# A graph and expert kernel: the last expert group over 128 columns, and the last three node tiles normalised and stored one by one

**Trace summary.** How to read it: one execution, slowest core, us unless ns; L and a number is a source line. 1 busy time by engine, 2 the same in 40 slices (tenths; PEclk the granted TensorE clock), 3 DMA queues, 4 the chain that set the end, 5 groups by cost and what they waited for, 6 DMA issues and landing times.

```text
span 775.1 us, 14523 instructions
## 1 busy us (share of the span) xinstructions
PE 710.9 (92%) x4571; PEld 661.7 (85%) x4571; DVE 500.4 (65%) x1211; ACT 455.0 (59%) x916; POOL 488.8 (63%) x513
## 2 busy tenths in 40 slices
PE   1179899999999999999999999999999599999993
PEld 0179789999999998999999999999998499999993
DVE  5565667866766667666665766666641676766773
ACT  3465776676677657667666766766640764454450
POOL 5477777777777777777777777777720263353341
PEclk9999999999999999999999999999999699999997
DMA  8863333333333333333333333333325100000001
GB/s 259 287 198 101 104 106 105 103 96 103 103 103 99 103 103 106 103 103 103 103 102 103 103 103 103 104 103 101 103 62 197 57 1 25 27 14 27 27 14 34
DMA packets 38607, 75.57 MB, mean 97 GB/s; under 512 B 7966, under 2 KB 22766, under 8 KB 38538
## 3 DMA queue, kind: packets, MB, share of 16 engines
q0 software_dynamic: 19968, 54.55, 24.4%
q1 hardware_dynamic: 18058, 19.34, 7.7%
q10 hardware_dynamic: 512, 0.85, 0.4%
HBM read 68.30 MB, written 6.41 MB: 96 GB/s over the span
## 4 chain that ended last, share of the span: by engine, by line
PE 81%; DMA 6%; POOL 4%; issue 3%; DVE 3%; ACT 2%; ACTq 0%; SPq 0%; POOLq 0%; DVEq 0%
PE ps L1223 39%; PE ps L1201 22%; PE ps L1161 6%; PE ps L1163 6%; PE ps L1162 6%; DMA gath<-xn_d,idx_col 4%; POOL gath L439 3%; DMA x<-in_x_dram 2%; ACT xn L555 1%; PE ps L1232 1%; DVE lo L858 1%; ACT ring L590 0%; ACT hi L577 0%; DMA xn_d<-xn 0%; DVE sel L852 0%
## 5 line engine op out<-in xcount | busy, mean ns | idle before, releaser
L439 POOL DMA_INDIRECT gath<-xn_d,idx_col x416 | 411.1, 988 | 134.2 <-issue 115.2
L1223 PE MATMUL ps<-w,ring 128*128 128x256 f32 (+1 forms) x1600 | 367.4, 379 | 0.0
L1223 PEld LDWEIGHTS ps<-w,ring 128*128 128x128 f32 (+1 forms) x1600 | 294.3, 189 | 35.1
L577 ACT ACTIVATE hi<-gath,norm_col 128x256 fp32r<-128x256 f32 x416 | 190.5, 502 | 145.6 <-PE ps L1201 79.1
L1201 PE MATMUL ps<-sel,hi 128*128 128x176 f32 (+2 forms) x832 | 191.3, 312 | 23.1 <-DVE lo L858 15.3
L858 DVE SCALAR_TENSOR_TENSOR lo<-gath,norm_col,hi 128x256 fp32r<-128x256 f32 x416 | 184.5, 476 | 25.1 <-ACT hi L577 24.9
L1201 PE MATMUL ps<-sel,lo 128*128 128x176 f32 (+2 forms) x832 | 168.2, 284 | 0.0
L1201 PEld LDWEIGHTS ps<-sel,hi 128*128 128x128 f32 x832 | 137.3, 195 | 32.1 <-issue 15.3
L590 ACT ACTIVATE ring<-ps 128x896 f32 (+1 forms) x139 | 129.3, 930 | 18.3 <-issue 13.6
L852 DVE TENSOR_TENSOR sel<-iota,ps 128x816 fp32r<-128x816 f32 (+1 forms) x139 | 138.0, 993 | 0.7 <-issue 0.4
L868 DVE TENSOR_TENSOR ps<-ps,ring 128x32 f32<-128x32 f32 x138 | 29.8, 216 | 157.3 <-PE ps L1201 106.9
(11 more groups left out here) (152 smaller groups left out, 573.6 us busy)
## 6 DMA issues: line engine op xcount, KB each, us to landing
gath<-xn_d,idx_col POOLq DMA_INDIRECT x416, 2.8
w<-in_L_gnn_weight_dram SPq DMA_DIRECT2D x16, 256.0 KB, 5.5
w_all<-in_L_ffn_W_dram SPq DMA_DIRECT2D x8, 512.0 KB, 7.5
out_dram<-o SPq DMA_DIRECT2D x11, 256.0 KB, 2.1
x<-in_x_dram SPq DMA_DIRECT2D x2, 640.0 KB, 8.6
xn_d<-xn SPq DMA_DIRECT2D x2, 640.0 KB, 3.5
w_raw<-in_L_ffn_W_dram SPq DMA_DIRECT2D x2, 512.0 KB, 4.2
x<-in_x_dram SPq DMA_DIRECT2D x1, 768.0 KB, 8.4
```

Source lines behind the costliest of these rows:

```text
L439: nc.gpsimd.indirect_dma_start(out=gath[:, slot, :], out_offset=None, in_=xn_d, in_offset=bass.IndirectOffsetOnAxis(ap=idx_flat[:, j:j + 1 ...
L577: nc.scalar.activation(hi[:, j % (2 * GT), :], gath[:, j % (4 * GT), :], ACT.Copy, scale=norm_flat[:, j:j + 1]).then_inc(hi_ready, 1)
L1223: done = mm(bank[4 + t % 2][0:n, 0:D], agg[:, h, r, col:col + n], w[:, r, h, :], start=k == 0, stop=k == UNITS - 1)
```

**Timings so far.**

| | us |
|---|---|
| median of 3 runs | 774.53 |
| lowest and highest | 772.45, 774.81 |
| the profiled execution's own time | 776.99 |
| its span, first to last instruction | 775.1 |
| between the two | 1.9 |

**Computes.**

```python
x = x + gnn(layernorm(x), weight[16], edge_weight1, src, dst, edge_type_16)
x = x + ffn(layernorm(x)[None], Wr, br, W1, b1, W2, b2, gamma, beta)[0]

def gnn(h, weight, norm, src, dst, rel_type):
    transformed = jnp.einsum('ni,rio->rno', h, weight)
    msg = transformed[rel_type, src] * norm
    return jax.ops.segment_sum(msg, dst, num_segments=3125)

def ffn(x, Wr, br, W1, b1, W2, b2, gamma, beta):
    # the router works on the mean over all nodes, so all nodes share two of the 8 experts
    top_w, top_i = top_k(softmax(softmax(mean(x) @ Wr + br) * scale), 2)
    h = gelu(einsum('nd,edf->enf', x, W1) + b1)
    y = einsum('enf,efd->end', h, W2) + b2
    out = sum over the two chosen experts of softmax(top_w) * y
    return layer_norm(out + x) * gamma + beta
```

**Change tried.**

`ffn1`, `gelu_group` and `gelu_lo` get a width m. For group 12 it is 128 (P) in place of 256, so the zeros are left out on PE, ACT and DVE. The number of instructions is the same there. The end is written out tile by tile (k = 0 and 1 are the two tiles of group 11, k = 2 is the tile of group 12). DVE does `residual_last(k)` and `norm_last(k)` in turn, POOL `rstd_last(k)` once per tile, and SP stores group 11 in two transfers, each as soon as its tile is there. In `norm_last` the wait for `rstd3_ready` stands behind the first instruction. On POOL `add_beta(12)` moves ahead of the `rstd` of group 11.

```diff
--- before.py
+++ after.py
@@ -386,12 +386,16 @@
                 for b in range(2):
                     store_out(2 * i + b, b)
             store_out(NG - 3, 0)
-            store_out(NG - 2, 1)
-            sp.wait_ge(o_ready, NG)
+
+            for k in range(2):
+                first = (NG - 2) * TG - OFF + k * P
+                sp.wait_ge(o_ready, NG - 1 + k)
+                sp.dma_start(out[first:first + P, :], o[:, 1, k, :]).then_inc(out_written[1], 16)
+            sp.wait_ge(o_ready, NG + 1)
             sp.dma_start(out[N_NODES - LAST:N_NODES - LAST + full, :], o[0:full, 0, 0, :]).then_inc(out_written[0], 16)
             sp.dma_start(out[N_NODES - LAST + full:N_NODES, :], o[full:LAST, 0, 0, :]).then_inc(out_written[0], 16)
             sp.wait_ge(out_written[0], 16 * (NG // 2) + 48)
-            sp.wait_ge(out_written[1], 16 * (NG // 2))
+            sp.wait_ge(out_written[1], 16 * (NG // 2) + 16)
 
 
         @block.gpsimd
@@ -479,6 +483,13 @@
                 nc.gpsimd.tensor_tensor(cols, cols, b2c[:].unsqueeze(1).to_broadcast([P, n, D]), ALU.add
                                         ).then_inc(xlb_ready, 1)
 
+            def rstd_last(k):
+
+                gi, s = (NG - 2, k) if k < 2 else (NG - 1, 0)
+                pool.wait_ge(mv3_ready, NG - 1 + k)
+                rstd_pool(mv3[:, gi % 2, s:s + 1, 1], rstd3[:, gi * 2 + s:gi * 2 + s + 1], 1, minus_half[:, 0:1],
+                          rstd3_ready, base_steps + NG - 1 + k)
+
             def rstd_out(gi, b, n, step_at):
                 pool.wait_ge(mv3_ready, gi + 1)
                 rstd_pool(mv3[:, b, 0:n, 1], rstd3[:, bass.ds(gi * 2, n)], n, minus_half[:, 0:n],
@@ -521,8 +532,11 @@
             with pool.Fori(1, 5) as i:
                 step(2 * i + 1, 1)
                 step(2 * i + 2, 0)
-            step(11, 1)
-            step(12, 0)
+            add_b2(12, 1)
+            add_beta(11, 2)
+            add_beta(12, 1)
+            for k in range(3):
+                rstd_last(k)
 
 
         @block.scalar
@@ -679,19 +693,19 @@
                 half = slice(k * NF, k * NF + NF)
                 nc.scalar.activation(w2_hi[:, half, :], w2_raw[:, half, :], ACT.Copy).then_inc(w2hi_ready, 1)
 
-            def gelu_group(gi, b, first=False):
+            def gelu_group(gi, b, first=False, m=TG):
                 for u in range(NU):
                     act.wait_ge(ffn1_done, gi * NU + (u + 1))
                     act.wait_ge(glo_ready, gi * NU + (u + 1))
                     for v in range(2):
                         q = 2 * u + v
-                        last = nc.scalar.activation(g[:, u % 2, v, :], bank[u][:, v * TG:(v + 1) * TG], ACT.Gelu,
+                        last = nc.scalar.activation(g[:, u % 2, v, 0:m], bank[u][:, v * TG:v * TG + m], ACT.Gelu,
                                                     bias=b1s[:, q:q + 1])
                     last.then_inc(gelu_done, 1)
                     act.wait_ge(gelu_done, gi * NU + (NU + u + 1))
                     if u == 0:
                         act.wait_ge(ffn2_done, gi * 2)
-                    nc.scalar.activation(g_hi[:, b, 2 * u:2 * u + 2, :], g[:, u % 2, :, :], ACT.Copy
+                    nc.scalar.activation(g_hi[:, b, 2 * u:2 * u + 2, 0:m], g[:, u % 2, :, 0:m], ACT.Copy
                                          ).then_inc(ghi_ready, 1)
                     if first and u < TOP_K:
                         w2_high(u)
@@ -701,7 +715,7 @@
             with act.Fori(0, 5) as i:
                 gelu_group(2 * i + 2, 0)
                 gelu_group(2 * i + 3, 1)
-            gelu_group(12, 0)
+            gelu_group(12, 0, m=P)
 
 
         @block.vector
@@ -1079,10 +1093,10 @@
                 if k == 0:
                     w1_lo_part(1)
 
-            def gelu_lo(gi, b, u):
+            def gelu_lo(gi, b, u, m=TG):
                 dve.wait_ge(ghi_ready, gi * NU + (u + 1))
-                V.tensor_tensor(g_lo[:, b, 2 * u:2 * u + 2, :], g[:, u % 2, :, :],
-                                g_hi[:, b, 2 * u:2 * u + 2, :].bitcast(F32), ALU.subtract).then_inc(glo_ready, 1)
+                V.tensor_tensor(g_lo[:, b, 2 * u:2 * u + 2, 0:m], g[:, u % 2, :, 0:m],
+                                g_hi[:, b, 2 * u:2 * u + 2, 0:m].bitcast(F32), ALU.subtract).then_inc(glo_ready, 1)
 
             def residual(gi, b, n):
 
@@ -1145,10 +1159,46 @@
             with dve.Fori(1, 5) as i:
                 step(2 * i + 1, 1)
                 step(2 * i + 2, 0)
-            step(11, 1)
-            step(12, 0)
-
-            norm_out(12, 0, 1)
+
+
+            def residual_last(k):
+                gi, s = (NG - 2, k) if k < 2 else (NG - 1, 0)
+                b = gi % 2
+                if s == 0:
+                    dve.wait_ge(o_ready, gi - 1)
+                    dve.wait_ge(xlb_ready, gi + 1)
+                dve.wait_ge(ffn2_done, gi * 2 + s + 3)
+                V.tensor_tensor(z[:, b, s, :], bank[4 + s][:, 0:D], xl[:, gi * 2 + s, :], ALU.add).then_inc(z_ready, 1)
+                dve.wait_ge(z_ready, gi * 2 + s + 3)
+                V.bn_stats(stat[:, s, :], z[:, b, s, :]).then_inc(stat3_ready, 1)
+                dve.wait_ge(stat3_ready, gi * 2 + s + 1)
+                nop_waits(dve)
+                V.bn_aggr(mv3[:, b, s, :], stat[:, s, :]).then_inc(mv3_ready, 1)
+
+            def norm_last(k):
+                gi, s = (NG - 2, k) if k < 2 else (NG - 1, 0)
+                b = gi % 2
+                dve.wait_ge(mv3_ready, NG - 1 + k)
+                V.scalar_tensor_tensor(out=z[:, b, s, :], in0=z[:, b, s, :], scalar=mv3[:, b, s, 0:1],
+                                       in1=gamma[:], op0=ALU.subtract, op1=ALU.mult).then_inc(zg_ready, 1)
+                dve.wait_ge(rstd3_ready, NG - 1 + k)
+                dve.wait_ge(xb_ready, gi + 1)
+                dve.wait_ge(out_written[b], gi * 8 - 8 if b else gi * 8 + 16)
+                dve.wait_ge(zg_ready, gi * 2 + s + 1)
+                V.scalar_tensor_tensor(out=o[:, b, s, :], in0=z[:, b, s, :], scalar=rstd3[:, gi * 2 + s:gi * 2 + s + 1],
+                                       in1=x[:, gi * 2 + s, :], op0=ALU.mult, op1=ALU.add).then_inc(o_ready, 1)
+
+            gelu_lo(12, 0, 0, m=P)
+            gelu_lo(12, 0, 1, m=P)
+            norm_out(10, 0, 2)
+            gelu_lo(12, 0, 2, m=P)
+            gelu_lo(12, 0, 3, m=P)
+            residual_last(0)
+            norm_last(0)
+            residual_last(1)
+            norm_last(1)
+            residual_last(2)
+            norm_last(2)
 
         @block.tensor
         def _(pe):
@@ -1290,7 +1340,7 @@
             last.then_inc(logits_ready, 1)
             pe.wait_ge(wts_ready, TOP_K)
             mm(bank[5][:, 16:16 + TOP_K], ones[0:1, :], rt[:, 15, 0:TOP_K], start=True, stop=True).then_inc(wcol_ps, 1)
-            def ffn1(gi, b):
+            def ffn1(gi, b, m=TG):
                 pe.wait_ge(xslo_ready, gi + 1)
                 for u in range(NU):
                     if isinstance(gi, int) and gi == 0:
@@ -1300,8 +1350,8 @@
                         k, f = divmod(2 * u + v, NF)
                         for kh in range(KH):
                             cols = slice(f * P, (f + 1) * P)
-                            last = split_product(bank[u][:, v * TG:(v + 1) * TG], w1_hi[:, k, kh, cols],
-                                                 w1_lo[:, k, kh, cols], xs_hi[:, b, kh, :], xs_lo[:, b, kh, :],
+                            last = split_product(bank[u][:, v * TG:v * TG + m], w1_hi[:, k, kh, cols],
+                                                 w1_lo[:, k, kh, cols], xs_hi[:, b, kh, 0:m], xs_lo[:, b, kh, 0:m],
                                                  kh == 0, kh == KH - 1)
                     last.then_inc(ffn1_done, 1)
 
@@ -1329,7 +1379,7 @@
                 ffn2(2 * i + 1, 1, 2)
                 ffn1(2 * i + 3, 1)
                 ffn2(2 * i + 2, 0, 2)
-            ffn1(12, 0)
+            ffn1(12, 0, m=P)
             ffn2(11, 1, 2)
             ffn2(12, 0, 1)
```

**Estimate beforehand.** The prediction took POOL's last work plus 9.07 us to its DRAIN's end as the bound. DVE's sums at 755.95, 758.75 and 761.55 bring POOL's end 1.88 us earlier: 774.53 - 1.9 = 772.6 us, range 770.9 to 774.5.

**Effect.** Run time stayed within half a per cent, down by 0.26%.

| | before | after |
|---|---|---|
| median, us | 774.53 (20 runs) | 771.97 (20 runs) |
| lowest and highest | 771.59, 775.98 | 770.36, 774.08 |
| ratio to before | | 0.9974, 95% interval 0.9964 to 0.9984 |
| profiled execution and its span | 776.99, 775.1 | 770.85, 769.0 |

A forecast was written before the change was run, and what follows sets the result against it.

The forecast's parts named there:

- The clock and the bound: End of span: PE's clock plays no part; POOL's last work sets the end, its DRAIN ending 9.07 us later.
- rival 2: POOL's DRAIN at the end counts from DVE's or the stores' end: 2.5 us gained, 772.1; chance 0.16.
- PE: ffn1(12) on PE: 48 products of 128 columns take 0.11 us each in place of 0.12, gaining 0.48 us.
- Rivals 3 and 5: ffn1(12)'s products stay at 0.12 us (1.4 us gained, 773.1; chance 0.12), or take 0.23 (778.4; chance 0.05).
- POOL's moved addition: add_beta(12) ends near 753.50, then norm_out(10) starts; DVE free at 755.92, addition costs nothing, uncovered 0.1 to 0.7 us.
- One tile's chain: DVE and POOL per tail tile: POOL done 2.37 us after the sum, a tile costing DVE 2.80 us.
- rival 1: POOL and DVE don't hinder each other in the tail: POOL done 2.06 after third sum, 2.2 us gained, 772.3; chance 0.12.
- the 0.31 us of waiting: Per tail tile, POOL shut out by DVE's first instruction; without this the sum would be 0.31 us better.
- The row from which I took the wait: Earlier trace rows: a small POOL sum took 0.69 us in place of 0.19, till just after a DVE copy ended.
- The rule cited in the prediction: Two-input DVE and SBUF-reading POOL instructions exclude each other; the first issued blocks the other for its whole length.
- The third sum: DVE's sum z for the last tile starts at 761.55; POOL's last work then ends at 763.92, 1.88 us earlier.
- Rival 4: The 9 us at the end hang on something earlier, PE's end at most: 0.48 us or nothing, 774.2; chance 0.10.

The follow-up runs named there:

- e1: Kernel before the change with only the narrower last group (128 columns), old tail kept; ratio to before 0.9998 (0.9986 to 1.001).
- e2: The change with the old width of 256 columns, so only the tile by tile tail; ratio to before 0.9975 (0.9962 to 0.9988).
- e3: The change with the first DVE instruction of norm_last waiting for POOL's power again; ratio to before 0.9984 (0.9970 to 0.9998).
- e4: The change with the last three tiles' power taken off POOL (square root on ACT, reciprocal on DVE); 765.98 us, ratio to before 0.9892.
- e6: The change with group 11 stored in one transfer after its second tile; one run, tail end at 25.7 us from ffn1(12)'s first product, as in the change.
- e7: The change with POOL additions 16, 64 and 256 elements wide ahead of the three variances; one run, tail end 26.6 us from ffn1(12)'s first product.
- e8: e4 with the last tile's 5-row store issued by ACT beside SP's 112-row store; median 765.46 us, ratio to before 0.9891.
- e5: The change with one more POOL addition at the end of POOL's program; one run, tail end 26.9 us from ffn1(12)'s first product.

**Why the prediction came out as it did.**

**The clock and the bound.** Right. The end of the span hung on POOL's last work and its DRAIN. The distance of 9.07 us is the same in before, the change, e1, e2, e3, e4, e6, e7 and e8, and 9.05 in e5. e4 shows that it isn't the stores or DVE (rival 2): with POOL done early the span ends with SP. The Trainium skill, VectorE: DVE Perf Modes, section "The DRAIN you can't avoid", has about 12 ns for such DRAINs on all engines. SP's 13 ns agrees; PE's 2.35 us and DVE's 0.52 us in the change and POOL's 9.7 to 12.4 us don't, and the measurement decides.

**PE.** Right in kind. The products came every 0.11 us, 5.31 in place of the 5.28 I had. The first product of `ffn2(11)` took 0.18 to the next one in place of 0.12, and the last product came at 13.88, 0.08 later than the sum says. Rivals 3 and 5 fall.

**POOL's moved addition.** It was covered, as forecast, but not in the way I wrote. Both additions ended at 748.99, 5.75 from the start, where I had 6.07, and `norm_out(10)` didn't wait for that but ran beside them from 5.08 on, two of its instructions taking 1.35. DVE was free at 751.13, 7.89 from the start, against 8.49 in the prediction, and then idled 0.65. The first sum came at 8.54 (forecast 8.52) because PE set it, not DVE. The cover came from the narrower low parts; in e2, without them, the addition delays the first sum. In e1, without the moved addition, DVE was free at 7.40: the addition costs DVE 0.49 us under that cover.

**One tile's chain.** This step failed. I said that DVE's first instruction would shut POOL out, with a variance of about 0.5 us, and POOL done 2.37 us after the third sum. The variance took 0.19, the sign that I had named for rival 1, and POOL was done after 2.12 us, which is rival 1's mechanism (2.06) with 0.05 for the longer power. The term was the 0.31 us of waiting; it measured 0.05. For the same reason a tile costs DVE 2.62 us (e2), not 2.80, and the second sum was PE's and not DVE's.

The row from which I took the wait didn't fit. In the earlier trace rows POOL's sum of 0.69 stands beside copies on DVE, which have one input. The one that I named starts at 18.04, which is 0.22 us after POOL's sum at 17.82, so DVE wasn't first there. Another one had started 0.11 us before POOL's sum. The timeline of DVE before has it:

```profile
17.71 0.42 DVE L753 CAST dstf_rows<-dst_rows 104x512 f32<-104x512 int32 x1
```

e7 shows what happens beside an instruction with two inputs: of two such instructions that start 0.04 us apart, POOL's ran through and DVE's was stretched, though DVE's stands first in the record. The rule cited in the prediction (the Trainium skill, SBUF - State Buffer, "Who interferes with whom") has the order of issue decide who blocks whom. That the two hinder each other agrees with e5 and e7, where DVE lost 1.00 us beside POOL's 1.26 and 0.57 beside POOL's 0.72. That DVE's lead of 0.04 us by the record is enough to win doesn't, and what I derived from it was too much. Beside a single element hardly anything was lost, 0.02 us on DVE and 0.05 on POOL. Why POOL wins here stays open.

**The third sum.** It came at 14.30, where the prediction had 761.55 - 747.43 = 14.12. 0.08 of that is PE's. 0.10 is a wait of its own: the chain of waits shows a semaphore instruction of DVE at L1170 ahead of the sum. Line 1170 by operation has it ahead of the first and third sum, which wait for three semaphores in the code, and not ahead of the second, which waits for one:

```profile
757.44 0.05 DVEq L1170
757.49 0.04 issue
757.54 0.43 DVE z L1171
```

```profile
L1170 DVEq EVENT_SEMAPHORE  x2: 50/50/50, 751.7 to 757.4; - x2
```

The third sum follows PE's last product by 757.54 - 757.12 = 0.42 us, the second by 754.56 - 754.24 = 0.32. The rows of before had both: group 11's first tile ends on PE at 753.19 + 23 x 0.12 = 755.95, and its sum comes at 756.37, 0.42 later. I had taken the 0.32 of the second. So POOL's end of 16.42, against 16.49 in the prediction, is the sum of two errors of opposite sign, 0.18 too early and 0.25 too late. With the third sum right and the chain wrong the gain would have come out as 1.7 us, the other way round as 2.1, so the closeness of the 1.9 us is partly luck.

**Rival 4** falls with e2: PE's last product starts 14.28 us after the start of `ffn1(12)`, as before, and the end comes 1.6 us earlier, with POOL's work. In e3 PE's is at 13.88, as in the change, and the end comes 0.4 us later. e1 alone wouldn't show it, since PE's end and POOL's move there by the same 0.4 us.

**Not settled.** What the 9.07 us are made of. At the start of the program POOL's DRAIN takes 0.17 us after four small fills; between the two lie 416 indirect transfers from POOL's queue. A kernel without those wasn't tried, so a link is a guess.

**What to carry to other kernels.**

Look under the closing line of the program, not only at the last store: the engine whose end sets the span can be one that was last used for a value of one element per row. If that engine has a long closing time of its own, give its last small jobs to another engine; here this took another 6.8 us off the tail, where the change itself had taken 2.0. When several tiles end a program, carry each through to its end as it comes, and check that one tile's chain is shorter than the producer's time for a tile: with 2.62 us against 2.88 the last tile started as soon as PE let it, and with 3.12 the tail lost 0.4 us.

**What the runs showed that I had not expected.**

- POOL's DRAIN ends 9.07 us after POOL's last work in nine profiles of ten, with lengths of 9.66 to 12.37 us depending on when it starts.
- POOL working beside a DVE instruction with two inputs stretches DVE's even when DVE's stands 0.04 us earlier in the record: 0.54, 0.65 and 1.05 us beside 16, 64 and 256 elements, where 0.48 is normal. Beside 2 x 256 elements on POOL that had started 0.06 us earlier it is 1.48.
- The untouched 743 us before the tail differ by about 5 us between profiles, so a single span says nothing on a change of 2 us; positions from a landmark within the program repeat within 0.01 to 0.02 us.
